# A transformer layer on eight cores: the products that spread the bias rows go ahead of the first transposes, with seven dummy products before them and four after the transposes

## The chip, the cores and the metric

The kernel runs on all 8 cores of one Trainium2 chip, two dies of four cores. Each core computes 8 of the 64 graphs with its own copy of the weights, and the cores exchange nothing. The time of an execution is the device time of the slowest core in microseconds (us). Its span, from the first to the last instruction that the profile shows, is a little shorter.

## What is computed

One layer over `x` (64 graphs, 128 nodes, 256 channels) with a mask `adj` (64 x 128 x 128). The reference, cut to what matters:

```python
nx = layernorm(x, ln1_g, ln1_b)
q = (nx @ Wq + bq).reshape(B, S, 8, 32)
k = (nx @ Wk + bk).reshape(B, S, 8, 32)
v = (nx @ Wv + bv).reshape(B, S, 8, 32)
scores = einsum('bqhd,bkhd->bhqk', q, k) / sqrt(32)
attn = softmax(where(adj_mask, scores, -1e9))
x = x + einsum('bhqk,bkhd->bqhd', attn, v).reshape(B, S, H) @ Wo + bo
nx = layernorm(x, ln2_g, ln2_b)
return x + gelu(nx @ W1 + b1) @ W2 + b2
```

## The kernel before

A core works its 8 graphs as 4 pairs, 256 tokens at a time. Every engine has its own program, written out by hand in order, and semaphores join them; an engine runs its instructions strictly in that order. There is no planner.

Products with weights take the weights in two parts: an upper part in a reduced fp32 format (`wqkv_hi`) and what is left (`wqkv_lo`). The tokens are split in the same way (`nt_hi`, `nt_lo`). A projection is then upper x upper, lower weights x upper tokens and upper weights x lower tokens: `project_upper` (line 911) has the first two, four products, and `project_lower` (line 919) the third, two products.

This is how a core starts, and the start is what the change touches:

- The DMA queue of SyncE (SP) loads graph 0 (`x_in[0]`), the small table `cols`, the three bias rows bv, bo and b2 into one partition (`bias_one`, semaphore `bias_in`, line 250), then Wq, the masks, the next pair and the rest. ScalarE's queue loads graph 1 and Wk.
- GpSimd (POOL) writes the identity matrix `ident`; from then on TensorE can work.
- VectorE (DVE) takes means and variances of pair 0 (lines 592, 597), POOL makes the inverse deviations (lines 287, 290), and DVE writes the normalised tokens `nx`, one graph after the other (line 605).
- TensorE (PE) turns `nx` into channels x tokens with four transposes (`transposed`, line 906).
- ScalarE (ACT) and DVE apply the layer norm's scale and shift as they read the transposes: ACT writes `nt_hi` of the first half (line 432), DVE `nt_hi` of the second half (line 618), then the full-precision `nt_sb` (line 621, ACT line 437) and the rests `nt_lo` (line 627, once for each half). DVE's order is written out as 618, 621, 627 for the first half, the statistics of pair 1 (592, 597), then 627 for the second half.
- PE makes the first keys (upper products of both halves, then the lower ones) and the first queries. ACT adds the bias to the keys (line 443), DVE to the queries (line 632).

Before its first real work PE runs dummy products of the identity with itself into a bank that nobody reads (`warm_up`, line 883). The numbers of them stand in `WARM` (line 40). `spread_biases` (line 887) copies the three bias rows to all 128 partitions: a row of ones, in one partition, times the bias rows, 512 and 256 columns wide, into banks 2 and 3. ACT copies the banks out (lines 412 and 414), behind its work on the first half and on Wq. The sums that need the rows come much later.

```python
pe.wait_ge(consts, 1)
warm_up(WARM[0])
pe.wait_ge(x_in[0], 16)
warm_up(WARM[1])
transposed(0)
spread_biases()
warm_up(WARM[2])
project_upper(K, k_ps(0, 0), 0, 0)
```

Behind that come, on PE: the rest of the first keys and queries, the transposes of pair 1, the scores of pair 0, and then a dense mix of attention and, from about 45 us on, the two products of the feed-forward part.

Of the kernel before, what the change touches and what calls it, by code (L numbers as in the profile page):

```python
# [16 lines left out]
def build_gnn_layer(nc, x, adj, columns, wq, wk, wv, bv, wo, bo, w1, w2, b2, out):  # L17
# [19 lines left out]
    EARLY = 2  # L37
    HB = 8
    NB = 2
    WARM = (10, 1, 2)  # L40
    assert S == P and H == 2 * P and HPT == 4 and FT == 8 and PAIRS == 4

    ctx = ExitStack()
    with ctx:
# [75 lines left out]
        def k_ps(i, k):  # L120
            if i < 2:
                return bank[(0, (6, 7)[i])[k]][:, 0:T2]
            return halves_of(0)[:, k, :]
# [752 lines left out]
        def _(pe):  # L876
# [6 lines left out]
            def warm_up(times):  # L883
                for _ in range(times):
                    nc.tensor.matmul(warm_ps, ident[:, :], ident[:, :], start=True, stop=True)

            def spread_biases():
                pe.wait_ge(ones_done, 1)
                pe.wait_ge(bias_in, 48)
                nc.tensor.matmul(bank[2][:, :], ones_one[:, :], bias_one[:, 0:2, :], start=True, stop=True)\  # L890
                    .then_inc(rows_mm, 1)
                nc.tensor.matmul(bank[3][:, 0:H], ones_one[:, :], bias_one[:, 2, :], start=True, stop=True)\
                    .then_inc(rows_mm, 1)

            def transposed(i):

                if i == 1:
                    pe.wait_ge(k_out, 1)
                elif i == 2:
                    pe.wait_ge(k_out, 2 * KT)  # L900
                elif i == 3:
                    pe.wait_ge(q_out, 3 * KT)
                for j in range(2):
                    pe.wait_ge(nx_done, 2 * i + j + 1)
                    for k in range(KT):
                        mm = nc.tensor.transpose(t_ps(i, k)[:, j * S:(j + 1) * S],
                                                 nx[:, i % 2, j, k * P:(k + 1) * P], ident[:, :])
                        if j == 1:
                            mm.then_inc(t_mm, 1)

            def project_upper(n, dst, i, m):
                pe.wait_ge(w_lo[n], KT)
                for k in range(KT):
                    pe.wait_ge(hi_done[k], i + 1)
                    for w in (wqkv_hi, wqkv_lo):
                        nc.tensor.matmul(dst, w[:, n, k, m * P:(m + 1) * P], nt_hi[:, i % 2, k, :],  # L916
                                         start=(k == 0 and w is wqkv_hi), stop=False)
# [159 lines left out]
            pe.wait_ge(consts, 1)  # L1077
            warm_up(WARM[0])
            pe.wait_ge(x_in[0], 16)
            warm_up(WARM[1])  # L1080
            transposed(0)
            spread_biases()
            warm_up(WARM[2])
            project_upper(K, k_ps(0, 0), 0, 0)
            project_upper(K, k_ps(0, 1), 0, 1)
# [138 lines left out]
```

## Time and profile before

| what | value |
|---|---|
| median of 3 runs | 106.95 us (106.59 to 108.95) |
| profiled execution, its own time | 106.55 us |
| span of its slowest core (core 5) | 104.8 us |
| spans of the eight cores | 103.5 to 104.8 us |
| PE busy, core 5 | 99.2 us of 104.8 (95%) |
| DVE, ACT, POOL busy | 76.3, 74.7, 53.4 us |
| granted TensorE clock, mean of a core | 0.983 (cores 2 and 5) to 1.000 |

Shares are of the slowest core's span. The granted clock has two levels, 1.2 and 2.4 GHz, shown as 0.50 and 1.00 of full speed.
### The profile page before, as it was taken

How to read it: one execution, taken by the hardware profiler on the slowest of the kernel's cores; microseconds unless marked ns; L12 is line 12 of the kernel's file. 1: busy time of each engine (PE TensorE's matmuls, PEld its weight loads, DVE VectorE, ACT ScalarE, POOL GpSimd, SP SyncE). 2: the span in 40 equal slices, each digit the busy share in tenths (PEclk: the TensorE clock that was granted, in tenths of full speed). 3: DMA queues.
4: the chain of work that ended last, by engine and by line, in shares of the span. 5: the costliest groups of instructions: out<-in, count | busy, mean ns of one | idle time of the engine just before them, and what ended most of it. 6: DMA issues, size and time to landing. Idle time of an engine off the chain costs nothing.

```text
span 104.8 us, 2790 instructions; the slowest of 8 cores (103.5 to 104.8 us)
## 1 busy us (share of the span) xinstructions
PE 99.2 (95%) x942; PEld 93.7 (89%) x942; DVE 76.3 (73%) x287; ACT 74.7 (71%) x243; POOL 53.4 (51%) x66
## 2 busy tenths in 40 slices
PE   4989999799999999999999999999999999999990
PEld 4947989798988999899899997999999999999990
DVE  0378469989999989999899897998455865302551
ACT  3337449999999997994599935919899859307900
POOL 3125369969969999939784969396200000000000
PEclk9995799999999999999999999999999999999999
DMA  2699998000000000000000000000000202000023
GB/s 56 203 236 270 287 321 283 11 3 0 0 6 0 0 6 3 0 0 9 0 3 0 0 0 6 0 6 0 3 0 0 100 22 85 0 0 0 0 87 119
DMA packets 5060, 5.57 MB, mean 53 GB/s; under 512 B 563, under 2 KB 4790, under 8 KB 5046
## 3 DMA queue, kind: packets, MB, share of 16 engines
q1 hardware_dynamic: 4630, 5.00, 15.8%
q10 hardware_dynamic: 416, 0.39, 1.1%
q8 instruction: 8, 0.13, 0.5%
q14 instruction: 6, 0.05, 0.2%
HBM read 4.34 MB, written 1.05 MB: 51 GB/s over the span
## 4 chain that ended last, share of the span: by engine, by line
PE 75%; POOL 10%; ACT 4%; DMA 3%; DVE 2%; issue 2%; POOLq 0%; DVEq 0%
PE bank L1070 22%; PE bank L1051 22%; PE bank L1009 7%; PE bank L986 6%; PE bank L916 4%; POOL pw L315 3%; PE bank L880 3%; DMA xs<-in_x 3%; POOL nt_lo L298 2%; PE bank L972 2%; POOL rstd L290 2%; PE bank L999 2%; PE bank L1023 2%; ACT nt_sb L425 2%; PE bank L922 2%
## 5 line engine op out<-in xcount | busy, mean ns | idle before, releaser
L456 ACT ACTIVATE pw<-pw,min_z 128x128 f32<-128x128 f32 x64 | 24.9, 398 | 2.7 <-DVE min_z L650 2.7
L721 DVE TENSOR_TENSOR h_lo<-h_sb,h_hi 128x256 fp32r<-128x256 f32 x32 | 15.1, 479 | 12.9 <-ACT h_sb L493 12.9
L315 POOL TENSOR_TENSOR pw<-pw,rinv 128x512 f32<-128x512 f32 x16 | 16.7, 1049 | 4.3 <-DVE rinv L658 4.0
L1070 PE MATMUL bank<-mlp_hi,h_hi 128*128 128x256 f32 x64 | 18.4, 288 | 0.2 <-ACT n_sb L475 0.2
L1051 PE MATMUL bank<-n_hi,mlp_hi 128*128 128x256 f32 x64 | 18.6, 291 | 0.0
L1051 PE MATMUL bank<-n_lo,mlp_hi 128*128 128x256 f32 x64 | 18.1, 283 | 0.0
L1070 PE MATMUL bank<-mlp_lo,h_hi 128*128 128x256 f32 x64 | 18.1, 283 | 0.0
L1051 PE MATMUL bank<-n_hi,mlp_lo 128*128 128x256 f32 x64 | 18.1, 283 | 0.0
L1070 PE MATMUL bank<-mlp_hi,h_lo 128*128 128x256 f32 x64 | 18.1, 283 | 0.0
L650 DVE CUSTOM_DVE_ANT_0 pw<-bank,mask_add 128x128 f32<-128x128 f32 x64 | 14.4, 282 | 0.0
L1070 PEld LDWEIGHTS bank<-mlp_hi,h_hi 128*128 128x128 f32 x64 | 12.3, 192 | 0.5 <-DVE h_lo L721 0.4
L456 ACT ACTIVATION_READ_ACCUMULATOR pw<-pw,min_z 128x1 f32 x64 | 12.6, 196 | 0.0
L1051 PEld LDWEIGHTS bank<-n_hi,mlp_hi 128*128 128x128 f32 x64 | 12.3, 192 | 0.1
L1070 PEld LDWEIGHTS bank<-mlp_lo,h_hi 128*128 128x128 f32 x64 | 12.3, 192 | 0.0
L1051 PEld LDWEIGHTS bank<-n_hi,mlp_lo 128*128 128x128 f32 x64 | 12.3, 192 | 0.0
L1070 PEld LDWEIGHTS bank<-mlp_hi,h_lo 128*128 128x128 f32 x64 | 12.3, 192 | 0.0
L1051 PEld LDWEIGHTS bank<-n_lo,mlp_hi 128*128 128x128 f32 x64 | 12.3, 192 | 0.0
L329 POOL TENSOR_TENSOR mlp_lo<-mlp_raw,mlp_hi 128x512 fp32r<-128x512 f32 x8 | 10.7, 1348 | 2.7 <-DVE mlp_hi L680 2.7
L489 ACT ACTIVATE h_hi<-bank,cols 128x256 fp32r<-128x256 f32 x16 | 7.7, 483 | 5.0 <-PE bank L1051 4.9
L986 PE MATMUL bank<-ident,pw 128*128 128x128 f32 x64 | 9.8, 276 | 0.8 <-POOL pw L315 0.6
L916 PE MATMUL bank<-nt_hi,wqkv_hi 128*128 128x256 f32 x32 | 9.5, 318 | 0.0
L493 ACT ACTIVATE h_sb<-bank,cols 128x256 f32<-128x256 f32 x16 | 7.8, 485 | 1.7 <-DVE h_lo L721 1.7
(88 smaller groups left out, 238.4 us busy)
## 6 DMA issues: line engine op xcount, KB each, us to landing
mlp_raw<-in_w SPq DMA_DIRECT2D x2, 1024.0 KB, 10.3
xs<-in_x SPq DMA_DIRECT2D x3, 256.0 KB, 6.6
out<-xs SPq DMA_DIRECT2D x3, 256.0 KB, 2.2
qkv_raw<-in_wk ACTq DMA_DIRECT2D x1, 256.0 KB, 3.7
qkv_raw<-in_wq SPq DMA_DIRECT2D x1, 256.0 KB, 5.2
qkv_raw<-in_wv SPq DMA_DIRECT2D x1, 256.0 KB, 5.3
wo_sb<-in_wo SPq DMA_DIRECT2D x1, 256.0 KB, 7.3
out<-xs SPq DMA_DIRECT2D x2, 128.0 KB, 1.7
```

What stands on the lines that cost most here:

```text
L315: nc.gpsimd.tensor_tensor(pw[:, u, hs, :], pw[:, u, hs, :], rinv[:, u, hs].unsqueeze(2).to_broadcast([P, HPT, S]), ALU.mult).then_inc(p_do ...
L329: nc.gpsimd.tensor_tensor(mlp_lo[:, n, part], mlp_raw[:, n, part], mlp_hi[:, n, part].bitcast(FP32), ALU.subtract)\
L456: nc.scalar.activation(pw[:, u, h, :], pw[:, u, h, :], ACT.Exp, bias=min_z[:, u, h:h + 1], scale=-1.0, accum_out=sums[:, u, h:h + 1]).then ...
L489: nc.scalar.activation(h_hi[:, n % HB, :], sums_of, ACT.Gelu, bias=b1_cols[:, f:f + 1]).then_inc(h_hi_done, 1)
L493: nc.scalar.activation(h_sb[:, n % 2, :], sums_of, ACT.Gelu, bias=b1_cols[:, f:f + 1]).then_inc(gelu_done, 1)
L650: nc.vector.tensor_tensor_reduce(out=pw[:, u, h, :], in0=s_ps[j][:, g % 2, k, :], in1=mask_add[:, g, :], scale=-SCALE, scalar=3e38, op0=AL ...
L721: nc.vector.tensor_tensor(h_lo[:, n % HB, :], h_sb[:, n % 2, :], h_hi[:, n % HB, :].bitcast(FP32), ALU.subtract).then_inc(h_lo_done, 1)
L916: nc.tensor.matmul(dst, w[:, n, k, m * P:(m + 1) * P], nt_hi[:, i % 2, k, :], start=(k == 0 and w is wqkv_hi), stop=False)
L986: mm = nc.tensor.transpose(pt_ps[:, h, :], pw[:, g % NB, HPT * k + h, :], ident[:, :])
L1009: mm = nc.tensor.matmul(wo_ps[:, b, :], oT[:, b, k, :], wo_sb[:, k, :], start=(k == 0), stop=(k == KT - 1))
L1051: mm = nc.tensor.matmul(up_ps(i, f), a[:, k, outs], b[:, i % 2, k, :], start=(n == 0), stop=(n == len(terms) - 1))
L1070: mm = nc.tensor.matmul(y_ps(i, j), a[:, n % HB, toks], b[:, f, :], start=(f == 0 and u == 0), stop=(f == FT - 1 and u == 2))
```

## The change

`WARM` goes from (10, 1, 2) to (7, 0, 4), and `spread_biases` moves from behind the first transposes to ahead of them:

```diff
-    WARM = (10, 1, 2)
+    WARM = (7, 0, 4)
...
             warm_up(WARM[0])
             pe.wait_ge(x_in[0], 16)
-            warm_up(WARM[1])
+            spread_biases()
             transposed(0)
-            spread_biases()
             warm_up(WARM[2])
```

Only PE's order changes; DVE, ACT, POOL and the DMA queues issue what they issued, in the same order. On PE, from its first instruction to the first transposes (in brackets the semaphores that an instruction waits for; `x0_in` is the load of graph 0, `bias_in` that of the bias rows):

```order
 L885 MATMUL bank<-ident 128x128 [waits consts]
-L885 MATMUL bank<-ident 128x128 x9
-L885 MATMUL bank<-ident 128x128 [waits x0_in]
+L885 MATMUL bank<-ident 128x128 x6
+L890 MATMUL bank<-bias_one,ones_one 128x512 [waits bias_in,ones_done,x0_in]
+L892 MATMUL bank<-bias_one,ones_one 128x256
 L906 MATMUL bank<-ident,nx 128x128 [waits nx_done]
```

Eleven dummies ahead of the transposes have become seven, and the two spreading products, with their wait for the bias rows, now stand between the dummies and the transposes.

On PE again, from the last of the four transposes to the first key product:

```order
 L906 MATMUL bank<-ident,nx 128x128
-L890 MATMUL bank<-bias_one,ones_one 128x512 [waits bias_in,ones_done]
-L892 MATMUL bank<-bias_one,ones_one 128x256
-L885 MATMUL bank<-ident 128x128 x2
+L885 MATMUL bank<-ident 128x128 x4
 L916 MATMUL bank<-nt_hi,wqkv_hi 128x256 [waits hi0_done,wk_lo_done]
```

The spreading products have gone from here, and two more dummies stand in their place.

## Rows read from the trace of the kernel before

**Rows 1.** Spans and mean granted clock, cores 0 and 5.

```profile
core 0: 104.3 us, clock 1.000
...
core 5: 104.8 us, clock 0.984
```

**Rows 2.** Chain that ended last, core 5: start us, us, what.

```profile
6.28 0.76 PE bank L906 x4
7.04 1.05 PE bank L890 x2
...
8.65 1.15 PE bank L885 x4
9.80 1.71 PE bank L916 x8
```

**Rows 3.** Chain that ended last, core 0, up to 14 us.

```profile
7.48 0.47 DVE nt_hi L618
...
10.28 0.42 DVE nt_lo L627
...
11.37 0.47 PE bank L916 x4
```

**Rows 4.** Timeline of weight loads (PEld), core 0: start us, us, engine, line, instruction.

```profile
1.51 4.77 PEld L885 LDWEIGHTS bank<-ident 128*128 128x128 f32 x22 [1.51 <-POOL eps L283]
6.16 0.87 PEld L906 LDWEIGHTS bank<-ident,nx 128*128 128x128 f32 x4
7.29 0.29 PEld L890 LDWEIGHTS bank<-bias_one,ones_one 1*128 1x128 f32 x2 [0.27 <-issue]
...
8.78 0.52 PEld L885 LDWEIGHTS bank<-ident 128*128 128x128 f32 x4 [0.33 <-issue]
9.22 0.19 PEld L916 LDWEIGHTS bank<-nt_hi,wqkv_hi 128*128 128x128 f32 x1
```

**Rows 5.** The same timeline, core 5.

```profile
1.51 4.12 PEld L885 LDWEIGHTS bank<-ident 128*128 128x128 f32 x22 [1.51 <-POOL eps L283]
6.28 0.53 PEld L906 LDWEIGHTS bank<-ident,nx 128*128 128x128 f32 x4 [0.66 <-DVE nx L605]
6.97 0.29 PEld L890 LDWEIGHTS bank<-bias_one,ones_one 1*128 1x128 f32 x2 [0.17 <-issue]
```

**Rows 6.** Windows 4.4 to 5.5 us, weight loads: busy us (loads touched), PEclk, DMA.

```profile
core 0: us, PEld busy (x), PEclk, DMA share, GB/s
4.40:5.50 1.10, 1.10 (x6) 1.00 0.61 193
...
core 4: us, PEld busy (x), PEclk, DMA share, GB/s
4.40:5.50 1.10, 1.10 (x9) 1.00 0.50 122
```

**Rows 7.** Windows by stage, weight loads of core 5.

```profile
8.20:11.60 3.40, 3.02 (x15) 0.51 0.93 256
```

**Rows 8.** Timeline of SP's DMA issues, core 5: the last bias row.

```profile
2.43 0.34 SPq L250 DMA_DIRECT2D bias_one<-in_b  x1
```

**Rows 9.** DMA issues, core 5: KB each, us from issue to landing.

```profile
qkv_raw<-in_wq SPq DMA_DIRECT2D x1, 256.0 KB, 5.2
...
cols<-in_columns SPq DMA_DIRECT2D x1, 10.0 KB, 2.6
```

**Rows 10.** Timeline of DVE, core 0: statistics, normalised tokens, queries out.

```profile
3.45 0.75 DVE L592 BATCH_NORM_STATS2 stats<-xs 128x6 f32<-128x256 f32 x2 [3.45 <-DMA xs<-in_x]
...
5.59 0.74 DVE L605 TENSOR_SCALAR nx<-xs,mv,rstd 128x256 f32<-128x256 f32 x2 [1.18 <-POOL rstd L290]
...
12.27 1.05 DVE L632 TENSOR_SCALAR q_sb<-bank,cols 128x256 f32<-128x256 f32 x2
```

**Rows 11.** Timeline of DVE, core 5: the second query half goes out.

```profile
13.59 0.48 DVE L632 TENSOR_SCALAR q_sb<-bank,cols 128x256 f32<-128x256 f32 x1 [0.23 <-PE bank L922]
```

**Rows 12.** Last weight load of core 0.

```profile
100.95 0.19 PEld L1070 LDWEIGHTS bank<-mlp_hi,h_lo 128*128 128x128 f32 x1
```

**Rows 13.** Last weight load of core 5.

```profile
101.74 0.19 PEld L1070 LDWEIGHTS bank<-mlp_hi,h_lo 128*128 128x128 f32 x1
```

## The prediction, made before the changed kernel ran

> **What bounds the kernel now.** I read the cores' spans first, since the slowest core is the time. Cores 2 and 5 are slowest and also the only ones whose clock is below 1 by more than a trace; core 5 stands against core 0 here, 104.8 against 104.3 us [rows 1]. So about half a microsecond between cores hangs on TensorE's clock. The stages show where: in core 5 the granted clock is 0.51 from 8.2 to 11.6 us, the lower level [rows 7]. PE ran its transposes, the one-row products that spread the biases and then dummies from 6.28 us without a pause before and at that fall [rows 2]. The first keys, eight products, then took 1.71 us, 0.214 each [rows 2]; at the upper level core 0 shows 0.47 for four, 0.118 each [rows 3].
>
> Next I read the chain of waits up to 14 us. In core 5 it runs through PE: transposes, spreading, dummies, keys [rows 2]. In core 0 it does not: there it runs through DVE, from the second half of `nt_hi` at 7.48 to the second `nt_lo`, done at 10.28 + 0.42 = 10.70, and PE waits for that [rows 3]. With an undisturbed clock the first keys are therefore set by when the transposes are done, and not by the spreading and dummies between them and the keys: that stretch lies beside DVE's work.
>
> Third, what a delay of the start costs at the end. The second query half is out in core 0 at 12.27 + 1.05 = 13.32 us, in core 5 at 13.59 + 0.48 = 14.07 [rows 10, 11], 0.75 apart. PE's last weight load is at 100.95 and 101.74, 0.79 apart [rows 12, 13]. What the start loses is not won back: PE is 95% busy and all of it shifts. So I price everything at the end of the first queries and carry it over one to one, against the slowest core's 14.07 and the profiled execution's own 106.55 us (its span is 104.8; the median of the runs, 106.95, is 0.4 above it).
>
> Last, the warm-up itself. All cores begin at the lower level. In core 0 the 22 loads of the eleven dummies reach up to the transposes at 6.16, (6.16 - 1.51) / 22 = 0.211 apart, so the whole warm-up is at the lower level, and so are the transposes, four in 0.87 us; the spreading behind them is at the upper one [rows 4]. In core 5 the same loads fill 4.12 us and the transposes 0.53: its clock rose inside the warm-up [rows 5]. From 4.4 to 5.5 us nine loads are touched where it has risen and six where not [rows 6]; nine is so in cores 1, 4 and 5, six in the other five.
>
> **The change part by part.** I follow a core like core 0, whose warm-up is at the lower level throughout, as five of eight are now; with fewer dummies they will not be fewer.
>
> *Seven dummies instead of eleven.* 14 loads by 0.211 end at 1.51 + 2.95 = 4.46, 1.7 us earlier. That gains nothing by itself: `nx` is complete only at 5.59 + 0.74 = 6.33 [rows 10]. The moved wait for graph 0 is free, since DVE had it at 3.45.
>
> *The spreading waits for the bias rows, and the transposes queue behind it.* The trace shows no landing for them. The last row is issued at 2.43 [rows 8]. From below: with the 2.6 us of the 10 KB table issued just ahead it lands at 5.0; from above: PE began to spread at 6.97 in core 5, for no DMA [rows 5, 9]. Wq, issued right after it, takes 5.2, so the queue is filling [rows 9]. I take 5.6, nearer to the small table's row, but for the latest of eight cores; PE then starts at 5.7. By the Trainium skill, page "DMA: Bandwidth & Descriptors", section "Anatomy of one DMA — SWDGE (gpsimd) path", a small transfer costs about 2.0 us, which it gives for DMAs issued by GpSimd. The rows disagree with carrying this over, as the table's 2.6 is already above it; by 2.0 the rows land at 4.4, and the sum below would be some 1.1 us less, 107.3.
>
> *The spreading at the lower level.* At the upper one it holds PE from 7.29 to the dummies at 8.78, 1.49 us [rows 4]. No row has it at the lower. From below 1.49, if one-row products don't slow. Full products do: dummies are 0.211 apart against (9.22 - 8.78) / 4 = 0.11 at the upper level [rows 4], a factor of 1.9, which makes 2.83. I take that, as these products too are a stream of columns. It ends at 5.7 + 2.83 = 8.53.
>
> *The transposes*, four in 0.87 [rows 4], end at 9.40 and not at 7.03. The key to the change is here: what stood behind them, hidden by DVE, now stands ahead, where DVE waits for it. Queued behind DVE's wait are lines 618, 621, both 627, and the statistics of pair 1.
>
> *DVE's chain* keeps its length: 0.45 from the transposes' end (7.03) to 7.48, and 3.22 from there to 10.70 [rows 3, 4]. So the second `nt_lo` is done at 9.40 + 0.45 + 3.22 = 13.07.
>
> *Four dummies instead of two, and the upper key products*: 8 loads by 0.211 and 8 products by 0.214 from 9.40 end at 12.80, under DVE's cover by 0.27. They cost nothing; if DVE's part were shorter by more than that, the dummies' extra 0.84 would begin to show.
>
> *Lower key products and queries*: in core 0 2.62 us from 10.70 to 13.32, at the upper level. The bounds for the changed kernel are that, and 16 products by (0.214 - 0.118) = 1.5 more if the level is still low. PE is dense from 8.5 on, so most should run at the upper one; I add 0.3.
>
> Sum: 13.07 + 2.62 + 0.3 = 15.99 against 14.07 is 1.9 us, and 106.55 + 1.9 = 108.4.
>
> A core whose clock rises inside the shorter warm-up (core 4, 5) spreads from 5.7 to 7.2 and transposes by 7.7, instead of 6.28 + 0.53 = 6.81: 0.9 later on DVE's chain, which with core 0's remaining lengths gives 7.7 + 0.45 + 3.22 + 2.62 = 14.0, level with core 5 now. So the low-level cores decide.
>
> Ends of the sum: rows landing at 5.0 and spreading at 1.49 give 5.1 + 1.49 + 0.87 + 0.45 + 3.22 + 2.62 = 13.8, below 14.07, so 106.3; rows at 6.9 and the low level to the end of the queries give 17.0 + 1.5 = 18.5, so 110.9.
>
> **The rivals.** *Not slower: the spreading fills the pause.* In core 5 PE stood 0.66 us before the transposes [rows 5]. If the rows land by about 6.2 - 1.5 - 0.1 = 4.6 and the level is high, the spreading is over when `nx` comes, the transposes start as now, and the sparse stretch ahead of the keys, where core 5 lost its clock, is filled with real products and four dummies. The slowest core is then like core 0: 106.55 - (104.8 - 104.3) = 106.1. For it: the pause is there, and the fall of rows 7 comes right behind the spreading. Against it: most cores have no pause and no high level then, and 4.6 needs a landing in 2.2 us where the table took 2.6.
>
> *The clock rises on the spreading as it does now on the dummies.* Core 0 changes level between its transposes and its spreading, around 7.2 [rows 4]. If one-row products serve as well as dummies, then from 5.7 to 7.2 the spreading does 0.79 of its 1.49, the rest ends at 7.9, the transposes (0.44 at the upper level) at 8.35, and 8.35 + 0.45 + 3.22 + 2.62 = 14.64: 0.6 us, 107.1. Against it: core 5 fell while it streamed such products. The Trainium skill, page "TensorE: Matmul & The Clock Gate", section "Loop structure matters more than you think", has back-to-back products keep the engine at its upper level. The trace doesn't bear that out for core 5, which did not pause from 6.28 on and fell; by that rule this rival's 107.1 would be the forecast.
>
> *Slower by over 2%: the lower level holds through the queries.* The long sparse stretch ahead of the dummies may put the rise behind the first queries in some core. All 16 products then are 0.096 longer, 1.2 us more than I counted: 109.7. For it: eight cores each draw, and the latest counts. Against it: dense work from 8.5 us.
>
> **How the numbers follow.** The forecast, low-level cores decide and rise during keys or queries: 0.60, 108.4 us, by itself 107.5 to 109.2. Rise on the spreading: 0.14. Pause filled, clock kept: 0.10. Low level through the queries: 0.16. The range 106.7 to 109.5 leaves out most of the filled pause, and the far part of the last rival. A measurement of this kernel tells about 2% from no change, 104.8 to 109.1. Below it lies next to nothing of any case, 0.02. Above it lie the last rival and a little of the forecast: 0.18. The rest, 0.80, is within 2%, most of it on the slow side.
>
> **What would show it.** Right: in most cores the 14 dummy loads are all of 333 ns and end near 4.5; line 890's first load stands at 5 to 6 with the DMA as its releaser; 2.5 us or more pass from it to the first transpose where the level is low; line 618 starts 1 to 2.5 us later than 7.48; second query halves out near 15 to 16.5 in the slowest core, PE's last load later by as much. The fall of rows 7 should be rare, but low-level durations reach to 10 us and beyond in several cores. Wrong: transposes still at 6.0 to 6.5; spreading of 1.5 us everywhere; or a start later by 1.5 us without a later end.

## The result and the profile after

The changed kernel takes 108.75 us (median of 6 runs, 107.97 to 109.52) against 106.81 us (median of 6). The ratio is 1.0187, 95% interval 1.0122 to 1.0252: slower, though the interval leaves open whether by 2%. Ratios here and below leave out executions in which one die lags behind the other at a lower clock, or that lie over 1.5% above the fastest of their kernel; of e1 this leaves too few for a ratio, of e10 three. The profiled execution is one of the quicker ones, 108.05 us, 1.5 us more than the one of before. Its spans (cores):

```profile
core 0: 105.7 us, clock 1.000
...
core 5: 106.3 us, clock 0.995
core 6: 104.3 us, clock 1.000
```

Core 0 lost 1.4 us against [rows 1], core 5, again the slowest, 1.5; cores 1 and 6 stayed at 104.4 and 104.3, the other four are at 105.6 to 105.9. The weight loads of core 5, as a timeline (start us, us):

```profile
1.51 3.06 PEld L885 LDWEIGHTS bank<-ident 128*128 128x128 f32 x14 [1.51 <-POOL eps L283]
4.85 0.50 PEld L890 LDWEIGHTS bank<-bias_one,ones_one 1*128 1x128 f32 x2 [0.28 <-issue]
5.87 0.33 PEld L892 LDWEIGHTS bank<-bias_one,ones_one 1*128 1x128 f32 x1 [0.52 <-issue]
6.72 0.33 PEld L892 LDWEIGHTS bank<-bias_one,ones_one 1*128 1x128 f32 x1 [0.52 <-issue]
7.70 0.71 PEld L906 LDWEIGHTS bank<-ident,nx 128*128 128x128 f32 x4 [0.65 <-issue]
8.40 1.83 PEld L885 LDWEIGHTS bank<-ident 128*128 128x128 f32 x8
...
11.82 1.04 PEld L922 LDWEIGHTS bank<-nt_lo,wqkv_hi 128*128 128x128 f32 x4
12.74 0.33 PEld L916 LDWEIGHTS bank<-nt_hi,wqkv_hi 128*128 128x128 f32 x1
...
13.13 0.19 PEld L916 LDWEIGHTS bank<-nt_hi,wqkv_hi 128*128 128x128 f32 x1
```

The dummies are over at 4.57, the spreading holds PE from 4.85 to 7.70, 2.85 us where it took 1.49 in core 0 of before [rows 4], and the transposes start at 7.70 and not at 6.28 [rows 5]. The loads go from 333 to 190 ns only at 13.1 us, inside the queries: everything ahead of that ran at the lower level. DVE in the same core (its timeline):

```profile
8.93 0.54 DVE L618 TENSOR_SCALAR nt_hi<-bank,cols 128x256 fp32r<-128x256 f32 x1 [1.89 <-PE bank L906]
...
11.68 0.41 DVE L627 TENSOR_TENSOR nt_lo<-nt_sb,nt_hi 128x256 fp32r<-128x256 f32 x1
...
14.64 0.48 DVE L632 TENSOR_SCALAR q_sb<-bank,cols 128x256 f32<-128x256 f32 x1 [0.24 <-PE bank L922]
```

DVE now waits 1.89 us for the transposes. In core 0 of before it did not wait for them at all: what ended last ahead of line 618 at 7.48 was the load of Wk, its split on ACT and DVE's own `wqkv_lo`, while the transposes' loads were over at 7.03 [rows 4]. Chain of core 0 before:

```profile
1.17 4.92 DMA qkv_raw<-in_wk
...
6.11 0.64 ACT wqkv_hi L418
...
6.78 0.66 DVE wqkv_lo L674 x2
```

From line 618 to the end of the second `nt_lo` its chain keeps its length, 12.09 - 8.93 = 3.16 us (3.22 in [rows 3]). The second query half is out at 15.12, 1.05 later than in [rows 11]. The chain that ended last runs from the first dummy on over PE alone:

```profile
1.52 3.35 PE bank L885 x14
4.87 0.01 issue
4.88 2.04 PE bank L890 x2
6.92 0.85 PE bank L892 x2
7.78 1.04 PE bank L906 x4
```

Behind the transposes PE and DVE come out almost level here: the first lower key product is loaded at 11.82, and the next one, which needs the second `nt_lo` (done at 12.09), between 12.1 and 12.2; without a wait it would have been at 12.03.

At the end of the program the delay is still whole, 102.86 against 101.74 in [rows 13]:

```profile
102.86 0.19 PEld L1070 LDWEIGHTS bank<-mlp_hi,h_lo 128*128 128x128 f32 x1
```

That is 1.12 of the 1.5 us; the last 0.4 lies behind it, in the stores: the last two landed in 1.7 us before and in 2.1 us here, by the DMA issues. Core 6, which did not lose, shows what decides (its weight loads):

```profile
4.86 0.49 PEld L890 LDWEIGHTS bank<-bias_one,ones_one 1*128 1x128 f32 x2 [0.29 <-issue]
5.60 0.19 PEld L892 LDWEIGHTS bank<-bias_one,ones_one 1*128 1x128 f32 x1 [0.24 <-issue]
6.03 0.18 PEld L892 LDWEIGHTS bank<-bias_one,ones_one 1*128 1x128 f32 x1 [0.24 <-issue]
6.55 0.42 PEld L906 LDWEIGHTS bank<-ident,nx 128*128 128x128 f32 x4 [0.33 <-DVE nx L605]
```

Its clock rose during the spreading, which then took 1.69 us. The chain that ended last in this core does not touch PE up to the second `nt_lo`: it runs over `nx`, done at 6.67, and `wqkv_lo` to line 618 at 7.32.

### The profile page after: what moved, and what is told of

Same layout as the page of the kernel before. It is cut to its first block, busy times and chain, and to the rows that moved or that the text cites. A ratio compares the mean times of both kernels' runs of the same rounds, so it can differ in the third digit from the quotient of the medians.

```text
span 106.3 us, 2782 instructions; the slowest of 8 cores (104.3 to 106.3 us)
## 1 busy us (share of the span) xinstructions
PE 100.7 (95%) x938; PEld 94.7 (89%) x938; DVE 76.6 (72%) x287; ACT 74.9 (70%) x243; POOL 53.4 (50%) x66
## 3 DMA queue, kind: packets, MB, share of 16 engines
HBM read 4.34 MB, written 1.05 MB: 51 GB/s over the span
## 4 chain that ended last, share of the span: by engine, by line
PE 80%; POOL 10%; ACT 4%; issue 2%; DVE 1%; POOLq 0%
PE bank L1070 22%; PE bank L1051 22%; PE bank L1009 7%; PE bank L986 6%; PE bank L885 5%; PE bank L916 4%; POOL pw L315 3%; PE bank L880 3%; POOL nt_lo L298 2%; PE bank L972 2%; PE bank L922 2%; PE bank L890 2%; PE bank L999 2%; PE bank L1023 2%; ACT nt_sb L425 2%
## 5 line engine op out<-in xcount | busy, mean ns | idle before, releaser
L329 POOL TENSOR_TENSOR mlp_lo<-mlp_raw,mlp_hi 128x512 fp32r<-128x512 f32 x8 | 10.7, 1343 | 2.6 <-DVE mlp_hi L680 2.6
## 6 DMA issues: line engine op xcount, KB each, us to landing
mlp_raw<-in_w SPq DMA_DIRECT2D x2, 1024.0 KB, 10.9
```

What stands on the lines that cost most here:

```text
L329: nc.gpsimd.tensor_tensor(mlp_lo[:, n, part], mlp_raw[:, n, part], mlp_hi[:, n, part].bitcast(FP32), ALU.subtract)\
```

## The experiments

The theory: what delays the transposes goes one to one into the time, once DVE waits for them, since its chain has no slack; what stands between the transposes and the keys is hidden under that chain; and the lower clock level makes both dearer. Each ratio is against the kernel before on the same chip.

**Each part alone.** The order alone, with the dummies as before:

```diff
             warm_up(WARM[1])
+            spread_biases()
             transposed(0)
-            spread_biases()
             warm_up(WARM[2])
```

> The spreading goes ahead of the transposes, the dummies stay as before (eleven ahead, two after). Theory (the place ahead of the transposes costs, because the vector engine waits for the transposes): the dummies reach to about 6.2 us in most cores, the spreading ends at 8 to 9, line 618 starts at 8.5 to 9.5 instead of 7.5, and the time is about 108.3 us, 107.3 to 110.5, so most of the change's 1.9 us comes with the order alone. Rival (only the number of dummies matters, since a shorter warm-up leaves the clock low): as before, 106.8.

Measured: 110.76 us (109.01 to 111.04, 6 runs; the kernel before had 106.74 on this chip). Three cores are the longest by the profile, 2, 4 and 6 (108.7 to 109.2 us), and they start alike. Core 4:

```profile
1.51 4.77 PEld L885 LDWEIGHTS bank<-ident 128*128 128x128 f32 x22 [1.51 <-POOL eps L283]
6.51 0.50 PEld L890 LDWEIGHTS bank<-bias_one,ones_one 1*128 1x128 f32 x2 [0.22 <-issue]
...
9.36 0.71 PEld L906 LDWEIGHTS bank<-ident,nx 128*128 128x128 f32 x4 [0.65 <-issue]
...
12.71 0.33 PEld L922 LDWEIGHTS bank<-nt_lo,wqkv_hi 128*128 128x128 f32 x1
```

Eleven dummies reach to 6.28, the spreading runs at the lower level behind them, and the transposes start at 9.36, 1.7 later than in the changed kernel. In the other five the level rose before or during the spreading and the transposes start at 7.25 to 8.03; four of these fell back to the lower level at the keys or queries and took 106.1 to 107.3 us. So the rival is out: the loss is there with eleven dummies as well, and in the three longest cores it is larger. The time is 2.5 us over the centre that was expected and above the range; the load at 12.71 shows the level still low at the lower key products.

The dummies alone, with the spreading left behind the transposes:

```diff
-    WARM = (10, 1, 2)
+    WARM = (7, 0, 4)
```

> Seven dummies ahead and four after, the spreading stays behind the transposes. Theory: the transposes are on time (6.3 us, line 618 at about 7.5), but the spreading, the four dummies and the first keys all run at the lower level, 2.8 + 1.7 + 1.7 us from about 7.3, and end at 13.5, past the second nt_lo (10.7): about 109.9 us, more than the changed kernel, with the wait at the keys and not at line 618. Rival (the place of the spreading is the whole loss): 106.8 or a little less. Rival (the number of dummies is the whole loss): 108.75, like the changed kernel.

Measured: 110.30 us, ratio 1.0338 (1.0312 to 1.0364), as the theory had it and against both rivals. Core 4 (weight loads, then DVE):

```profile
5.88 0.72 PEld L906 LDWEIGHTS bank<-ident,nx 128*128 128x128 f32 x4 [1.31 <-issue]
6.93 0.50 PEld L890 LDWEIGHTS bank<-bias_one,ones_one 1*128 1x128 f32 x2 [0.33 <-issue]
...
9.78 1.78 PEld L885 LDWEIGHTS bank<-ident 128*128 128x128 f32 x8 [0.65 <-issue]
```

```profile
10.77 0.42 DVE L627 TENSOR_TENSOR nt_lo<-nt_sb,nt_hi 128x256 fp32r<-128x256 f32 x1 [0.83 <-ACT nt_sb L437]
...
15.74 0.48 DVE L632 TENSOR_SCALAR q_sb<-bank,cols 128x256 f32<-128x256 f32 x1 [3.57 <-PE bank L922]
```

The transposes are early, but spreading, dummies and keys at the lower level run far past the second `nt_lo` at 11.19. The early transposes gain DVE little, too: line 618 starts at 7.36 in this core, behind its `wqkv_lo`, which had to wait until 6.68 for ACT's `wqkv_hi`. The two halves of the change are not additive: the dummies alone cost 3.6 us, the order alone 2.3 to 4.3, both together 1.9.

Eleven dummies ahead, spreading, transposes, four dummies:

```diff
-    WARM = (7, 0, 4)
+    WARM = (11, 0, 4)
```

> The changed kernel with eleven dummies ahead of the spreading instead of seven, four behind the transposes. Theory (more dummies ahead put the spreading later, and in the cores that rise on them the clock then falls behind the sparse stretch; the two further dummies behind the transposes bring it back sooner than in e1_order_only): 109.4 us, between the changed kernel's 108.75 and e1's 110.8. Rival (a longer warm-up repairs the changed kernel, since the spreading then runs at the upper level): 107.5 or less.

Measured: 109.06 us median of 10, but in two groups: three executions at 107.19 to 107.56, seven at 109.03 to 109.19. The ratio, 1.0057 (1.0013 to 1.0101), stands on the lower group. The profiled execution belongs there (107.56): in its slowest core the spreading ran mostly at the upper level, from 6.50 to 8.34, and no core fell back behind it. In the lower group no core is longer than 105.7 us; in the upper one, one to four cores of either die take 107.2 to 107.4 and the others at most 106.0. So the rival holds in the lower group, and the upper one is near the theory's 109.4; whether its long cores spread at the lower level, as in e1, was not profiled and stays open.

**The spreading left out.** Of the changed kernel, and of the kernel before:

```diff
-                nc.tensor.matmul(bank[2][:, :], ones_one[:, :], bias_one[:, 0:2, :], ...)
-                nc.tensor.matmul(bank[3][:, 0:H], ones_one[:, :], bias_one[:, 2, :], ...)
...
-                    nc.scalar.activation(bias_rows[:, 0:2, :], halves_of(2), ACT.Copy)
+                    nc.scalar.activation(bias_rows[:, 0:2, :], zeros[:, :, :], ACT.Copy)
```

> The changed kernel without the two spreading products (the bias rows of v, out and b2 are zeros copied by the scalar engine from a tile that GpSimd clears; the three biases are left out of the result). Theory: with seven dummies the transposes wait for nx alone, line 618 starts near 7.5, the four dummies and keys at the lower level end by 10.7, under the vector engine's cover: about 106.2 us, 105.9 to 107.0, so the spreading ahead of the transposes costs 1.7 to 2.8. Rival (the late clock by itself costs it): still over 108.

Measured: 106.53 us, ratio 0.9984 (0.996 to 1.0007). Without the spreading, seven dummies and a late clock cost nothing that can be seen: of the change's 1.9 us practically all hangs on the spreading ahead of the transposes. This kernel still waits for the bias rows there, so that wait alone costs nothing either.

> The kernel before without the two spreading products (the rows are zeros copied by the scalar engine, so the biases of v, out and b2 are left out). Theory (the spreading behind the transposes costs only through the clock of the cores that fall): no core falls to the lower level after its first rise, second query halves out at 13.2 to 13.4 us everywhere, 106.3 us. Rival (it costs its 1.5 us on the path of the keys): 105.3. Rival (it costs nothing): 106.75.

Measured: 106.28 us, ratio 0.9957 (0.9926 to 0.9988), and in the profile no core's loads went back to 333 ns after their first rise. So in its old place the spreading costs about 0.5 us and not its 1.5 us of PE. The clock is the likely way: a core with a mean clock below 0.99, the mark that the fall of [rows 7] leaves, stands in 16 of the 19 executions of the kernel before on this chip and in 1 of these 8.

**Terms of the sum.** The changed kernel without the four dummies behind the transposes:

```diff
-    WARM = (7, 0, 4)
+    WARM = (7, 0, 0)
```

> The changed kernel without the four dummies behind the transposes. Theory (they are hidden under the vector engine's chain, and they bring TensorE's clock up before the keys and queries): line 618 starts where it does in the changed kernel, at 8.9 in most cores, the first keys start earlier, at 9.5, but the upper level comes later and the lower keys and queries run partly at the lower one: 109.6 us, 108.9 to 110.3. Rival (they are hidden and do nothing): 108.75, as the changed kernel. Rival (they hold up the keys): 108.0 or less.

Measured: 110.02 us, ratio 1.0307 (1.0275 to 1.0339). Core 1, the slowest, in weight loads and DVE:

```profile
5.71 0.49 PEld L890 LDWEIGHTS bank<-bias_one,ones_one 1*128 1x128 f32 x2 [1.14 <-issue]
...
8.56 0.71 PEld L906 LDWEIGHTS bank<-ident,nx 128*128 128x128 f32 x4 [0.65 <-issue]
```

```profile
12.54 0.41 DVE L627 TENSOR_TENSOR nt_lo<-nt_sb,nt_hi 128x256 fp32r<-128x256 f32 x1
...
16.61 0.48 DVE L632 TENSOR_SCALAR q_sb<-bank,cols 128x256 f32<-128x256 f32 x1 [0.80 <-PE bank L922]
```

From the second `nt_lo` (12.95) to the second query half (17.09) it takes 4.14 us, the bound of 2.62 + 1.5 that the prediction gave for the lower level. The dummies are hidden, as priced, but they earn 1.3 us. The way is the clock: here it stays low through the queries, where in the changed kernel it came up inside the queries in core 5 and ahead of them in the other low-level cores.

The narrow spreading product twice:

```diff
+                nc.tensor.matmul(bank[3][:, 0:H], ones_one[:, :], bias_one[:, 2, :], start=True, stop=True)
                 nc.tensor.matmul(bank[3][:, 0:H], ones_one[:, :], bias_one[:, 2, :], start=True, stop=True)...
```

> The changed kernel with the second spreading product, 256 columns, run twice. Theory (what stands ahead of the transposes goes one to one into the time): two more loads at 0.427 apart at the lower level, line 618 later by 0.85 us in most cores, and the time 0.85 longer, 109.6 us, up to 110.2 where the clock shifts too. Rival (the transposes wait for something else): 108.75.

Measured: 109.50 us, ratio 1.0259 (1.0224 to 1.0293): 0.75 over the changed kernel, near to the 0.85 of one to one.

**Is it the one-row products, or the wait for their rows?** Seven full dummies in place of the spreading, behind the same wait:

```diff
-            spread_biases()
+            pe.wait_ge(ones_done, 1)
+            pe.wait_ge(bias_in, 48)
+            warm_up(7)
             transposed(0)
```

> The changed kernel with seven full dummies in the place of the two spreading products, behind the same wait for the bias rows (the rows are zeros, so the biases of v, out and b2 are left out). At the lower level they hold TensorE for 14 x 0.213 = 3.0 us, as long as the spreading (2.85). Theory (the wait for the late bias rows and what stands behind it ahead of the transposes set the time; the dummies also bring the clock up a little sooner): 108.2 us, 107.2 to 108.7, with line 618 later than 9 in the core whose rows land last. Rival (it is the one-row products that hurt, by leaving the clock low): 106.9 or less.

Measured: 108.47 us, ratio 1.0192 (1.016 to 1.0225), near the changed kernel's 1.0187. Full products hurt there as much as one-row ones: the rival falls. Core 3, the slowest (the lines of this kernel are shifted, 887 are the dummies and 904 the transposes):

```profile
1.51 3.06 PEld L887 LDWEIGHTS bank<-ident 128*128 128x128 f32 x14 [1.51 <-POOL eps L284]
5.82 3.06 PEld L887 LDWEIGHTS bank<-ident 128*128 128x128 f32 x14 [1.25 <-issue]
8.76 0.87 PEld L904 LDWEIGHTS bank<-ident,nx 128*128 128x128 f32 x4
```

PE stood 1.25 us at the wait, which the profile shows as "issue", and then paid the lower level. The same kernel with the wait moved behind the transposes:

```diff
-            pe.wait_ge(ones_done, 1)
-            pe.wait_ge(bias_in, 48)
             warm_up(7)
             transposed(0)
+            pe.wait_ge(ones_done, 1)
+            pe.wait_ge(bias_in, 48)
             warm_up(WARM[2])
```

> As e9_dummies_instead, but the wait for the bias rows stands behind the transposes, ahead of the last four dummies, so that fourteen full dummies run without a break up to the transposes (the biases of v, out and b2 are left out). Theory (the landing of the bias rows is a term of its own): the dummies end at 7.5 us at the latest and sooner where the clock rises, line 618 starts at 7.2 to 8.1, 106.9 us; the difference to e9 is the price of the wait, about 1.3 us. Rival (the wait costs little, since the rows land by 4.9): within 0.3 us of e9.

Measured: 106.78 us, ratio 1.0017 (0.9995 to 1.0038). With the same products ahead of the transposes, the wait for the bias rows is worth 1.7 us, more than the 1.3 expected. The pause in the dummies goes, and the level is up by the transposes in every core; how the 1.7 divides between the two was not measured. Together with e3 this says what the loss needs: the wait without products behind it costs nothing (106.53), the products without the wait cost nothing (106.78), and the two in a row cost 1.8 us (108.47), as only then are the transposes that late: in the slowest cores of the three profiles they are loaded at 6.41, 7.43 and 8.76.

**A better version.** Three dummies between the transposes and the spreading, none behind it:

```diff
-    WARM = (10, 1, 2)
+    WARM = (10, 1, 3)
...
             transposed(0)
-            spread_biases()
             warm_up(WARM[2])
+            spread_biases()
```

> The order of before with three dummies between the transposes and the spreading and none behind it (ten, one, three). Theory (in cores 2 and 5 of before the clock fell because little but one-row products ran behind the transposes, and what stands between transposes and keys is hidden up to the second nt_lo): no core falls to the lower level after its first rise, second query halves out at 13.2 to 13.4 us in all cores, about 106.0 us, 0.7% less than before. Rival (the place of the dummies makes no difference to the clock): 106.8, with falls in one to three cores as before.

Measured: 106.43 us, ratio 0.9975 (0.9954 to 0.9997). In the profile no core fell back to the lower level. Falls became rarer and did not vanish: three of the 12 executions (107.11 to 109.24) have a core at 0.968 to 0.984, against 20 of the 23 of the kernel before on this chip. The gain, 0.3 us, is less than half of the 0.7 expected. DVE's timeline in core 1 shows the rest:

```profile
10.78 0.43 DVE L627 TENSOR_TENSOR nt_lo<-nt_sb,nt_hi 128x256 fp32r<-128x256 f32 x1 [0.19 <-ACT nt_sb L437]
```

The second `nt_lo` waits for ACT's `nt_sb`, which stands behind the copies of the bias rows, which wait for the later spreading. So ACT's order was changed, too:

```diff
+            first_transposed_out()
             bias_rows_out(0)
             bias_rows_out(1)
-            first_transposed_out()
```

> Three dummies between the transposes and the spreading, as in e4_dummies_between, and on the scalar engine the second half's nt_sb (line 437) goes ahead of the two copies of the bias rows. In e4 the second nt_lo waited for that nt_sb, which stood behind the copies, by about 0.2 us. Theory: line 627's second half ends 3.2 us after line 618 starts, as before, and not 3.43, and the time is 106.2 us, 0.2 less than e4 and 0.5% less than before. Rival (the copies now hold up the keys' way out, or the slowest core is set elsewhere): 106.4 or more.

Measured: 106.10 us, ratio 0.9946 (0.9919 to 0.9974), half a percent better than the kernel before. Core 0, one of its two slowest (104.4 us):

```profile
6.15 0.76 PEld L906 LDWEIGHTS bank<-ident,nx 128*128 128x128 f32 x4
6.88 0.75 PEld L885 LDWEIGHTS bank<-ident 128*128 128x128 f32 x6
7.75 0.29 PEld L890 LDWEIGHTS bank<-bias_one,ones_one 1*128 1x128 f32 x2
```

```profile
7.26 0.54 DVE L618 TENSOR_SCALAR nt_hi<-bank,cols 128x256 fp32r<-128x256 f32 x1 [0.24 <-PE bank L906]
...
10.10 0.41 DVE L627 TENSOR_TENSOR nt_lo<-nt_sb,nt_hi 128x256 fp32r<-128x256 f32 x1
```

From line 618 to the end of the second `nt_lo` it is 3.25 us again.

## Why the prediction was right, and where not

Forecast 108.4, measured 108.75, by the mechanism that was named, with one term of the sum mis-sized and one reading of the rows incomplete. The profiled execution's queries came 1.05 us late where the sum had 1.9, and 0.4 of its 1.5 us are in the stores, which the sum did not have: that part of the agreement is luck. By its steps:

- *The start costs one to one.* Right: 1.05 us at the queries, 1.12 at the last weight load, and e6's extra 0.85 came out as 0.75.
- *The first keys are set by when the transposes are done.* Too short as read from core 0: there the rows ahead of 7.48 lead over Wk and `wqkv_lo` and not over the transposes. The two ends lay close (`wqkv_lo` done at 7.44; where DVE did wait for the transposes, in cores 3 and 6, line 618 started at 7.42 and 7.54), so a later start cost almost at once, as forecast. Earlier transposes would have gained little, as e2 shows.
- *Seven dummies gain nothing by themselves.* Right, with e3: without the spreading they leave the time at 0.998. As a change alone, with the spreading in its old place, they cost 3.6 us (e2); the prediction did not price that.
- *The wait for the bias rows.* The term that was mis-sized in the profiled execution: PE started at 4.85 and not at 5.7, with "issue" in the row and no DMA named, and all eight cores were between 4.79 and 4.97. PE stood 0.22 to 0.40 us there, and 0.22 also in e1's core 4, where PE came to the spreading only at 6.51, later than any profile shows it held up by the rows (6.23); so at most 0.18 us of it was a wait for the rows. That took 0.85 out of the sum. Other kernels with the same start show a later landing in their slowest cores, 5.71 in e5, 6.16 in e6 and 5.82 in e9, and e11 gives the wait 1.7 us. So the profiled execution, whose 108.05 is 0.7 under the median, probably had the rows earlier than most; the other executions of this kernel were not profiled. The fixed cost of about 2.0 us that the Trainium skill states for a DMA issued by GpSimd (page "DMA: Bandwidth & Descriptors", section "Anatomy of one DMA — SWDGE (gpsimd) path") would put the landing at 2.43 + 2.0 = 4.43, an estimate. The early starts agree with it, the late ones do not.
- *The spreading at the lower level, 2.83 us.* Measured 2.85.
- *The transposes, 0.87.* Measured 0.71.
- *DVE's chain, 0.45 + 3.22.* Measured 8.93 - 8.41 = 0.52 and 3.16.
- *The dummies and upper keys are hidden.* Right, by less than 0.1 us in core 5 and by 0.42 to 0.66 us of waiting in the other low-level cores, whose level rose during the upper keys. That the dummies also earn something by the clock was not in the prediction; e5 shows 1.3 us.
- *Lower keys and queries, 2.92.* Measured 15.12 - 12.09 = 3.03, the level rising inside the queries.
- *Low-level cores decide.* Right: the six whose clock rose late lost 1.1 to 2.1 us of span, cores 1 and 6 at most 0.2.

Of the rivals, the clock rose during the spreading in cores 1 and 6 alone, and there it stayed up; in the other six the spreading ran at the lower level to its end, 2.85 us in core 5. The Trainium skill (page "TensorE: Matmul & The Clock Gate", section "Loop structure matters more than you think") has products that follow back to back keep the engine at its upper level. Cores 1 and 6 agree with that once their level had risen; core 5 of before, where it fell, does not. The filled pause came with the same rise: in cores 1 and 6 the transposes were loaded at 6.67 and 6.55, the span stayed within 0.2 us of before, and neither core decides the time. The low level through the queries is e5's and e1's case, not the changed kernel's in its profile.

## What to carry to other kernels

Ahead of moving filler work, look for what waits behind it on another engine: here 1.5 us of PE between transposes and keys cost half a microsecond, and the same work ahead of the transposes cost 1.9 us. Dummies that bring the clock up are worth something by their place as well as by their number (four behind the transposes earned 1.3 us), and a wait for a small, late transfer in the middle of them can cost more than the transfer seems to be worth: 1.7 us between e9 and e11. After such a move follow the outputs as well: e4 left 0.3 us with copies on ACT that stood in the written order ahead of something urgent, and e7 took it back.

## What the runs showed of the hardware that was not expected

The same program met its rise to the upper clock level at very different moments: in the changed kernel between the loads at 4.86 and at 5.60 in core 6, at 10.7 to 10.9 in core 0, at 13.1 in core 5, with the same work ahead of it. The fall is not tied to the one-row products alone: in e3, which has none, 4 of 12 executions have a core with a mean clock of 0.984, the mark of a fall. Three rows of 1 KB, the last issued at 2.43, had landed when PE went on to them at 4.61 in one core (e6) and held it until 6.23 in another (e5). And a product of a single row takes the array at the lower level as long for each column as a full one: the two passes of line 892, 512 columns together, held PE 0.85 us in core 5, and a dummy's pass of 128 columns 0.213.
